# Two lists of expert tiles per layer instead of one

## The chip, the cores and the metric
One core of one Trainium2 chip runs the whole network in one launch. The metric is the device time in microseconds of one execution. All numbers are float32, except small 0/1 matrices in bfloat16.

## The reference
The input is 64 images. Each image is cut into 64 patches, which become 64 tokens of width 128; with the class token that is 65 tokens an image and 4160 in all. Then follow, cut to what matters:

```python
h = tok(x)                                   # patches @ W, class token, positions
h = h + L0_attn(layernorm(h))                # gated scan, projection, layernorm
h = h + L0_ffn(layernorm(h))                 # experts: 8, each token to its best 2
h = h + L1_attn_a(layernorm(h))              # 8 heads, masked
h = h + L1_ffn(layernorm(h))                 # attention, layernorm, 8 experts, best 1

# L0_ffn:  w = softmax(top2(logits));  out = sum_k w_k * (silu(h1) * h2) @ fc2[e_k]
# L1_ffn:  e = argmax(probs);          out = probs[e] * gelu(t @ W1[e]) @ W2[e]
```

Only the experts that a token chose are computed. So each layer sorts its tokens by expert first, and how many go to which expert is known only on the chip.

## The kernel before
**Groups.** The 4160 tokens are worked in 8 groups of 520 (8 images). The first stage takes a group through patch embedding, scan, normalisation and routing, as a pipeline over an index `i` in which group `g` is embedded at `i = g` and its routing settled at `i = g + 4`. TensorE, ScalarE (ACT), VectorE (DVE) and GpSimd (POOL) each run their own queue in order, and wait for each other by semaphores. The order within a step `i` is written out by hand in `p1_tensor`, `p1_scalar`, `p1_vector` and `p1_gpsimd`.

**Routing of a group.** VectorE picks the best experts (`choose`), TensorE counts how many earlier tokens went to the same expert (`rank`), and VectorE adds the running count of each expert, `next_row`, to give each token its place (`settle`, five steps a group). Each expert has a region of its own in a table in HBM, `slots0` or `slots1`. POOL writes the rows there by indirect DMA, line 815 in `scatter`: 104 rows a DMA, five DMAs a group for each choice, so ten a group in layer 0 and five in layer 1.

**The list.** After the last group, `route_vector` (lines 820 to 857) makes on VectorE the list of tiles: 72 tiles of 128 rows in layer 0 and 40 in layer 1, each with its expert (`tile_expert`) and first row (`tile_row`). ACT writes a tail of 128 empty rows behind each expert's last row (`write_tails`, line 865), so that the last tile of an expert reads valid rows.

**The experts.** SP (`experts_sync`) fetches for each tile the weights (line 911, 258 KB) and the rows (line 916), into rings of 8 buffers. It waits for the list, fetches eight weights, waits until all scatters and tails have landed, and fetches rows; from then on rows run three tiles behind weights in the same queue. For each tile TensorE turns the rows (line 951), multiplies by the first matrix (`up`, line 960, 8 matmuls in the profile's count) and by the second (`down`, line 968; 4 in layer 0, 8 in layer 1). In layer 0 ACT copies the turned rows (line 992) and applies silu (line 998), and VectorE makes the hidden layer (line 1023); in layer 1 VectorE copies the turned rows (line 1018) and ACT applies gelu (line 1004). VectorE adds the bias and weighs the result (lines 1034 to 1041), and POOL writes it to HBM by indirect DMA (line 938). TensorE's emission for tile `t` is: turn `t+2`, `up(t+1)`, `down(t)`. VectorE may reuse a result buffer only when the result of eight tiles before has been written.

**Layer 1** repeats this after two attentions (`attention_*`). Their last steps hold only the end of the last group's work and the routing of groups 5 to 7.

Of the kernel before, what the change touches and what calls it, by code (L numbers as in the profile page):

```python
# [11 lines left out]

# [12 lines left out]
D = 128  # L25
# [6 lines left out]
TP = 104  # L32
# [14 lines left out]
LAG = 3  # L47
HALF = GI // 2 * S
# [35 lines left out]
def build_program(nc, d):  # L84
    ctx = ExitStack()
    with ctx:  # L86
# [90 lines left out]
        peak, at = carve(at, D, (2, 2, 4))  # L177
# [5 lines left out]
        got, at = carve(at, TP, (2, 2, T, D))  # L183
        hb2, at = carve(at, TP, (2, T, D))
        yg, at = carve(at, TP, (T, D))
        assert at <= 2 * (KF + 1) * 512

# [8 lines left out]
        rt = []  # L196
        for _ in range(9):
            r, at = carve(at, TP, (NT, E))
            rt.append(r)
        rv = []  # L200
        for _ in range(8):
            r, at = carve(at, TP, (NT,))
            rv.append(r)
        re = []
        for _ in range(5):
            r, at = carve(at, TP, (E,))
            re.append(r)
# [3 lines left out]
        past_n, at = carve(at, 1, (4, max(NE)))  # L211

# [43 lines left out]
        s_scattered = sem("rows_scattered")  # L256
# [330 lines left out]
        def p1_vector(dve):  # L587
# [16 lines left out]
            def emit(i, par):  # L604
# [201 lines left out]
        def scatter(pool, layer, g, k, first=0, end=T):  # L806


            pool.wait_ge(rs[layer]["settled"], SETTLE * (g + 1))
            for t in range(g * T + first, g * T + end):  # L810
                if layer:
                    row = rowbuf[:, t, :]
                else:
                    row = second[:, g % 2, t - g * T, :] if k else rowbuf[:, t, D:ROW]
                pool.indirect_dma_start(out=d[f"slots{layer}"],  # L815
                                        out_offset=bass.IndirectOffsetOnAxis(ap=slot[:, k, t:t + 1], axis=0),
                                        in_=row, in_offset=None)\
                    .then_inc(s_second[g % 2] if k else s_scattered, 16)

        def route_vector(dve, layer):  # L820


            q = rs[layer]
            N = NE[layer]
            count = [0]

            def then(ins):
                count[0] += 1
                ins.then_inc(q["step"], 1)
                dve.wait_ge(q["step"], count[0])  # L830

            dve.wait_ge(q["settled"], SETTLE * G)
# [7 lines left out]
            then(dve.tensor_tensor_scan(re[1], ones[:, 0:E], re[0], 0.0, ALU.mult, ALU.add))  # L840

            ends = re[1][0:1, 0:E - 1].unsqueeze(1).broadcast_to([1, N, E - 1])
            then(dve.tensor_tensor(past[:, 0:N, 0:E - 1], ends,
                                   tile_no[:, 0:N].unsqueeze(2).broadcast_to([1, N, E - 1]), ALU.is_le))
            dve.tensor_tensor(past2[:, 0:N, 0:E - 1], past[:, 0:N, 0:E - 1],
                              re[0][0:1, 0:E - 1].unsqueeze(1).broadcast_to([1, N, E - 1]), ALU.mult)
            then(dve.tensor_reduce(past_n[:, 0, 0:N], past[:, 0:N, 0:E - 1], AX.X, ALU.add))
            dve.tensor_copy(tile_expert[:, 0:N], past_n[:, 0, 0:N])
            then(dve.tensor_reduce(past_n[:, 1, 0:N], past2[:, 0:N, 0:E - 1], AX.X, ALU.add))

            then(dve.tensor_tensor(past_n[:, 2, 0:N], tile_no[:, 0:N], past_n[:, 1, 0:N], ALU.subtract))
            then(dve.tensor_scalar(past_n[:, 3, 0:N], past_n[:, 2, 0:N], float(ET), None, ALU.mult))
            then(dve.scalar_tensor_tensor(out=past_n[:, 1, 0:N], in0=past_n[:, 0, 0:N], scalar=float(CAP),
                                          in1=past_n[:, 3, 0:N], op0=ALU.mult, op1=ALU.add))

            dve.tensor_tensor(tile_row[:, 0:N], past_n[:, 1, 0:N],
                              next_row[0:1, E - 1:E].broadcast_to([1, N]), ALU.min).then_inc(s_tiles, 1)

        def write_tails(act, layer):

            act.wait_ge(s_tail_rows, layer + 1)
            width = ROW if layer else D + 2
            for e in range(E):
                row = act.value_load(tail_row[0:1, e:e + 1])
                act.dma_start(d[f"slots{layer}"][bass.ds(row, ET), :], tails[:, layer, ROW - width:ROW]).then_inc(s_tails, 16)


# [33 lines left out]
        def experts_sync(sp, layer):  # L901
# [17 lines left out]
            sp.wait_ge(s_tiles, layer + 1)  # L919
            for t in range(RING):  # L920
                fetch(t)
            sp.wait_ge(s_scattered, 16 * NT * (layer + 1))
            for k in range(2):
                sp.wait_ge(s_second[k], 16 * T * G // 2)
            sp.wait_ge(s_tails, 16 * E * (layer + 1))
            for t in range(RING - LAG):
                fetch_rows(t)
            for t in range(RING, N + LAG):
                fetch_rows(t - LAG)
                if t < N:  # L930
                    fetch(t)

# [77 lines left out]
        def experts_vector(dve, layer):  # L1010
# [3 lines left out]
            def emit(t, r):  # L1014
                if layer == 1 and within(t + 2, layer):
# [392 lines left out]
        def attention_vector(dve):  # L1408
# [100 lines left out]
            for i in range(ATT_FIRST, ATT_END):  # L1509
                for m in range(4):  # L1510
# [10 lines left out]
                    if m == 0:  # L1521
# [117 lines left out]
        def _(pe):  # L1639
# [6 lines left out]
            pe.wait_ge(s_tiles, 2)  # L1646
# [4 lines left out]
        def _(act):  # L1651
# [10 lines left out]
            write_tails(act, 0)  # L1662
            experts_scalar(act, 0)
            attention_scalar(act)
            write_tails(act, 1)
# [3 lines left out]
        def _(dve):  # L1669
            p1_vector(dve)  # L1670
            route_vector(dve, 0)
# [5 lines left out]
            route_vector(dve, 1)  # L1677
# [118 lines left out]
```

## Time and profile before
| what | us |
|---|---|
| median of 3 runs | 924.09 |
| the runs | 924.09, 915.83, 925.03 |
| profiled execution, its own time | 928.27 |
| its span, first to last instruction | 926.3 |
| TensorE busy, matmuls | 722.2 |
| TensorE's mean granted clock | 0.882 |

Times in the profile are counted from the start of the span. PE is TensorE, PEld its weight loads, DVE VectorE, POOL GpSimd, SP the queue that only issues DMAs. A row of a timeline gives the start, the length, the engine, the line of the kernel, the operation, what it writes and reads, and in square brackets how long the engine had been idle before it and what ended that. PEclk is the granted clock of TensorE, where 1.00 is 2.4 GHz and 0.50 is 1.2 GHz.

### The profile page before, as it was taken

The numbers are of one execution on the slowest core, as the hardware profiler recorded it, in microseconds if no ns is written. First come the engines' busy times: TensorE is split into PE (matmuls) and PEld (weight loads), VectorE is DVE, ScalarE is ACT, GpSimd is POOL, SyncE is SP. The second block draws the span as 40 slices with busy tenths as digits, with TensorE's granted clock in tenths as the row PEclk, the third lists the DMA queues.
The fourth block names the chain that finished last, engine by engine and source line by source line (L and its number), as shares of the span: only waits on it lengthen the run. The fifth ranks groups of instructions, "written<-read, shape, count | busy, mean of one in ns | idle before, by whom it ended". The sixth has DMA issues, their size and how long they took to land. (4 is left out here: it accounts for less than half of the span.)

```text
span 926.3 us, 22632 instructions
## 1 busy us (share of the span) xinstructions
PE 722.2 (78%) x7296; PEld 534.3 (58%) x7297; DVE 599.3 (65%) x2121; ACT 381.6 (41%) x1039; POOL 390.2 (42%) x405
## 2 busy tenths in 40 slices
PE   4999988974207999982888888888888888419995
PEld 1455544543206888871565665666666666309995
DVE  0268989998634667674676666567888967524543
ACT  0112222211103455542766666666655663005552
POOL 0213677777672555552111112111325454743443
PEclk9999999995557999995899999899999998559998
DMA  9955556200054787844111300000000010177770
GB/s 371 369 223 209 221 228 238 81 22 23 26 154 140 220 226 219 222 121 95 25 25 29 133 2 2 2 2 4 2 2 26 18 34 26 42 213 206 222 227 33
DMA packets 58920, 108.46 MB, mean 117 GB/s; under 512 B 10003, under 2 KB 36035, under 8 KB 55627
## 3 DMA queue, kind: packets, MB, share of 16 engines
q1 hardware_dynamic: 46224, 86.67, 29.4%
q0 software_dynamic: 8064, 15.99, 5.4%
q10 hardware_dynamic: 4539, 4.60, 1.6%
q8 instruction: 54, 0.88, 0.4%
q14 instruction: 39, 0.32, 0.1%
HBM read 89.66 MB, written 17.55 MB: 116 GB/s over the span
## 5 line engine op out<-in xcount | busy, mean ns | idle before, releaser
L449 PE MATMUL ps<-arena,wp 128*128 128x512 f32 (+1 forms) x304 | 143.6, 616 | 12.7 <-DMA wp<-in_wp 12.7
L320 POOL TENSOR_SCALAR spread<-mv 104x5 f32<-104x5 f32 x40 | 14.9, 374 | 291.5 <-DVE mv L307 291.2
L960 PE MATMUL ps<-arena 128*128 128x128 f32 x896 | 123.6, 282 | 0.0
L960 PEld LDWEIGHTS ps<-arena 128*128 128x128 f32 x896 | 112.1, 197 | 1.6 <-issue 0.3
L968 PE MATMUL ps<-down_w,arena 128*128 x608 | 96.6, 293 | 7.5 <-issue 3.4
L449 PEld LDWEIGHTS ps<-arena,wp 128*128 128x128 f32 (+1 forms) x304 | 56.9, 197 | 75.3 <-issue 70.1
L938 POOL DMA_INDIRECT results<-arena,row_of x72 | 69.1, 960 | 69.5 <-DVE arena L1039 67.5
L815 POOL DMA_INDIRECT slots<-rowbuf,slot x80 | 84.6, 1058 | 32.6 <-issue 20.4
L968 PEld LDWEIGHTS ps<-down_w,arena 128*128 128x128 f32 x608 | 77.6, 192 | 17.2 <-issue 14.6
L951 PE MATMUL ps<-ident,arena 128*128 128x128 f32 x112 | 32.1, 287 | 45.4 <-DMA arena<-slots 44.6
L1344 ACT ACTIVATE arena<-ps,key_bias,frame 128x260 f32<-128x260 f32 x128 | 62.4, 569 | 12.0 <-PE ps L1199 11.9
L1023 DVE SCALAR_TENSOR_TENSOR arena<-ps,arena 128x128 f32<-128x128 f32 x144 | 43.8, 346 | 35.7 <-ACT arena L998 34.5
L1004 ACT ACTIVATE arena<-ps,arena 128x128 f32<-128x128 f32 x160 | 45.7, 368 | 47.0 <-PE ps L960 47.0
L998 ACT ACTIVATE arena<-ps,arena 128x128 f32<-128x128 f32 x144 | 45.1, 364 | 48.0 <-PE ps L960 48.0
L1307 ACT ACTIVATE arena<-ps 128x640 f32<-128x640 f32 x64 | 45.2, 707 | 44.3 <-PE ps L1149 32.8
L1430 DVE TENSOR_REDUCE arena<-ps 128x8 f32<-128x520 f32 x64 | 44.7, 698 | 29.0 <-PE ps L1136 28.3
L1034 DVE TENSOR_TENSOR arena<-ps,bias 128x128 f32<-128x128 f32 x112 | 32.7, 292 | 47.5 <-issue 47.3
L938 POOL DMA_INDIRECT stored_out<-arena,row_of x40 | 38.4, 960 | 56.7 <-DVE arena L1041 54.5
L325 POOL TENSOR_TENSOR rstd<-spread,halves 104x5 f32<-104x5 f32 x48 | 58.0, 1208 | 4.0
L1146 PE MATMUL ps<-ident,arena 128*128 128x128 f32 x256 | 44.2, 300 | 9.9 <-ACT arena L1329 9.7
L815 POOL DMA_INDIRECT slots<-second,slot x40 | 43.5, 1087 | 12.2 <-issue 12.2
L334 DVE TENSOR_SCALAR xn<-rowbuf,mv,rstd 104x128 f32<-104x128 f32 x120 | 45.3, 442 | 3.5 <-POOL rstd L325 3.5
(196 smaller groups left out, 1477.2 us busy)
## 6 DMA issues: line engine op xcount, KB each, us to landing
arena<-in_xa SPq DMA_DIRECT2D x24, 1536.0 KB, 9.5
arena<-in_up SPq DMA_DIRECT2D x112, 258.0 KB, 3.1
arena<-slots SPq DMA_DIRECT2D x40, 129.0 KB
arena<-slots SPq DMA_DIRECT2D x72, 65.0 KB
arena<-results SPq DMA_DIRECT2D x16, 260.0 KB
down_w<-in_down SPq DMA_DIRECT2D x1, 2048.0 KB, 9.3
slots<-rowbuf,slot POOLq DMA_INDIRECT x80
wp<-in_wp ACTq DMA_DIRECT2D x3, 384.0 KB, 17.4
```

What stands on the lines that cost most here:

```text
L325: pool.tensor_tensor(rstd[:, :], spread[:, :], halves[:, :], ALU.pow).then_inc(q["rstd_ready"], 1)
L334: last = dve.tensor_scalar(dst[:, t, :], src[:, t, :], mv[:, t, 0:1], rstd[:, t:t + 1], ALU.subtract, ALU.mult)
L449: last = pe.matmul(ps[:, par, :], wp[0:rows_n, c, :], xs[0:rows_n, par, c, :], start=(c == 0), stop=(c == KF))
L815: pool.indirect_dma_start(out=d[f"slots{layer}"], out_offset=bass.IndirectOffsetOnAxis(ap=slot[:, k, t:t + 1], axis=0), in_=row, in_offset ...
L938: pool.indirect_dma_start(out=d["out"] if layer else d["results0"], out_offset=bass.IndirectOffsetOnAxis(ap=row_of[:, r:r + 1], axis=0), i ...
L960: last = pe.matmul(ps[:, bank + r % 2, at * ET:(at + 1) * ET], up_w[:, r, f * D:(f + 1) * D], rowsT[:, r % 2, :], start=True, stop=True)
L968: last = pe.matmul(ps[:, 4 + r % 2, 0:D], hid[:, r % 2, c, :], down_w[:, bass.ds(e, 1), c, :].squeeze(1), start=(c == 0), stop=(c == U - 1))
L998: last = act.activation(silu_h[:, r1 % 2, c * ET:(c + 1) * ET], ps[:, r1 % 2, c * ET:(c + 1) * ET], ACT.Silu, bias=up_w[:, r1, 4 * D + c:4 ...
L1004: last = act.activation(hid[:, r1 % 2, c, :], ps[:, r1 % 2, c * ET:(c + 1) * ET], ACT.Gelu_apprx_tanh, bias=up_w[:, r1, 4 * D + c:4 * D + ...
L1307: act.activation(probT[:, n % 2, :, :].rearrange("p j s -> p (j s)"), ps[:, 4:6, :].rearrange("p a n -> p (a n)")[:, 0:5 * D], ACT.Copy)\
L1344: last = act.activation(keys4[:, ub, 4 * h:4 * h + 4, x, :], ps[:, bank, 0:HALF].rearrange("p (a s) -> p a s", s=S), ACT.Identity, bias=ke ...
L1430: dve.tensor_reduce(peak[:, n % 2, :, :], s, AX.X, ALU.max).then_inc(q["peak_ready"], 1)
```

## The change
Each layer now has two lists. The first is made when the first `CUT` groups are settled (6 of 8 in layer 0, 5 of 8 in layer 1). It holds `FIRST` tiles (24 and 12) which are already full of rows, by rounding each expert's count down to whole tiles. The second list holds all the rest (48 and 28 tiles), by rounding up and leaving out the tiles used; the number of tiles stays 72 and 40. `first_tiles` stands in VectorE's queue at step 9 of the first stage, just ahead of the last use of line 334 there, and at step 17 of the attention, before the routing's line 334 of that step. `last_tiles` stands in VectorE's expert work, ahead of its part of step `t = 0` (`LIST_AT`).

SP waits for the first list and the scatters of the first groups, and fetches weights and rows at once. The scatters of the other groups have a semaphore of their own. Ahead of the rows of tile `FIRST`, SP waits for those, for the second rows and for the tails. The eight tails are written by SP itself instead of ACT, behind the weights of tile 10 (layer 0) and of tile 8 (layer 1).

Since the weights of layer 1 now arrive while the attention runs, `got` moves to the part of the arena that the weight ring uses, and `peak` becomes a tensor of its own.

```diff
+CUT = (6, 5)
+FIRST = (24, 12)
+TAILS_AT = (10, 8)
+LIST_AT = (0, 0)
...
                     norm_stats(dve, n_out, ht, 2 * g + 2)
+                    if i == CUT[0] + 3:
+                        dve.wait_ge(rs[0]["settled"], SETTLE * CUT[0])
+                        first_tiles(dve, 0)
...
-                    .then_inc(s_second[g % 2] if k else s_scattered, 16)
+                    .then_inc(s_second[g % 2] if k else s_early if g < CUT[layer] else s_scattered, 16)
...
-        def route_vector(dve, layer):
+        def tiles_of(dve, layer, ends, jump, n):
+            then = functools.partial(listed, dve, layer)
+            then(dve.tensor_tensor(past[:, 0:n, 0:E - 1], ends[0:1, 0:E - 1].unsqueeze(1).broadcast_to([1, n, E - 1]),
+                                   tile_no[:, 0:n].unsqueeze(2).broadcast_to([1, n, E - 1]), ALU.is_le))
+            dve.tensor_tensor(past2[:, 0:n, 0:E - 1], past[:, 0:n, 0:E - 1],
+                              jump[0:1, 0:E - 1].unsqueeze(1).broadcast_to([1, n, E - 1]), ALU.mult)
+            then(dve.tensor_reduce(past_n[:, 0, 0:n], past[:, 0:n, 0:E - 1], AX.X, ALU.add))
+            dve.tensor_scalar(past_n[:, 2, 0:n], tile_no[:, 0:n], float(ET), None, ALU.mult)
+            then(dve.tensor_reduce(past_n[:, 1, 0:n], past2[:, 0:n, 0:E - 1], AX.X, ALU.add))
+        def first_tiles(dve, layer):
+            n = FIRST[layer]
+            then(dve.tensor_tensor(re[4], next_row[:, :], regions[:, :], ALU.subtract))
+            then(dve.tensor_scalar(counted_i[:, 0, :], re[4], 0.0, None, ALU.add))
+            then(dve.tensor_single_scalar(counted_i[:, 1, :], counted_i[:, 0, :], ET.bit_length() - 1,
+                                          ALU.arith_shift_right))
+            then(dve.tensor_copy(re[0], counted_i[:, 1, :]))
+            dve.tensor_scalar(re[5], re[0], -float(ET), float(CAP), ALU.mult, ALU.add)
+            then(dve.tensor_tensor_scan(re[1], ones[:, 0:E], re[0], 0.0, ALU.mult, ALU.add))
+            tiles_of(dve, layer, re[1], re[5], n)
+            dve.tensor_copy(tile_expert[:, 0:n], past_n[:, 0, 0:n])
+            dve.tensor_tensor(tile_row[:, 0:n], past_n[:, 1, 0:n], past_n[:, 2, 0:n], ALU.add).then_inc(s_tiles, 1)
+            then(dve.tensor_tensor(re[2], re[0], re[1], ALU.subtract))
+            then(dve.tensor_scalar(re[3], re[2], float(n), 0.0, ALU.add, ALU.max))
+            then(dve.tensor_tensor(used, re[3], re[0], ALU.min))
+        def last_tiles(dve, layer):
+            first, n = FIRST[layer], NE[layer] - FIRST[layer]
+            dve.wait_ge(rs[layer]["settled"], SETTLE * G)
+            dve.tensor_copy(tail_row[:, :], next_row[0:1, :]).then_inc(s_tail_rows, 1)
...
+            then(dve.tensor_tensor(re[3], re[0], used, ALU.subtract))
+            dve.tensor_scalar(re[5], re[2], float(ET), float(CAP), ALU.mult, ALU.add)
+            then(dve.tensor_tensor_scan(re[1], ones[:, 0:E], re[3], 0.0, ALU.mult, ALU.add))
+            dve.tensor_scalar(re[4], used, float(ET), None, ALU.mult)
+            tiles_of(dve, layer, re[1], re[5], n)
...
-            sp.wait_ge(s_tiles, layer + 1)
+            first = FIRST[layer]
+            sp.wait_ge(s_tiles, 2 * layer + 1)
             for t in range(RING):
                 fetch(t)
-            sp.wait_ge(s_scattered, 16 * NT * (layer + 1))
-            for k in range(2):
-                sp.wait_ge(s_second[k], 16 * T * G // 2)
-            sp.wait_ge(s_tails, 16 * E * (layer + 1))
+            sp.wait_ge(s_early, 16 * T * sum(CUT[:layer + 1]))
+            if layer == 0:
+                for k in range(2):
+                    sp.wait_ge(s_second[k], 16 * T * ((CUT[0] + 1 - k) // 2))
             for t in range(RING - LAG):
                 fetch_rows(t)
             for t in range(RING, N + LAG):
+                if t - LAG == first:
+                    sp.wait_ge(s_scattered, 16 * T * (G * (layer + 1) - sum(CUT[:layer + 1])))
+                    for k in range(2):
+                        sp.wait_ge(s_second[k], 16 * T * G // 2)
+                    sp.wait_ge(s_tails, 16 * E * (layer + 1))
                 fetch_rows(t - LAG)
+                if t == first:
+                    sp.wait_ge(s_tiles, 2 * layer + 2)
                 if t < N:
                     fetch(t)
+                if t == TAILS_AT[layer]:
+                    sp.wait_ge(s_tail_rows, layer + 1)
+                    for e in range(E):
+                        write_tail(e)
...
             def emit(t, r):
+                if isinstance(t, int) and t == LIST_AT[layer]:
+                    last_tiles(dve, layer)
...
+                        if i == CUT[1] + G + 4:
+                            dve.wait_ge(rs[1]["settled"], SETTLE * CUT[1])
+                            first_tiles(dve, 1)
...
             p1_scalar(act)
-            write_tails(act, 0)
             experts_scalar(act, 0)
```

## Rows read from the trace of the kernel before
**Rows 1.** The page's 40 slices of the span: busy tenths of TensorE.
```profile
PE   4999988974207999982888888888888888419995
```
**Rows 2.** Busy time by stage: stretch, length, engines, granted clock, DMA share, GB/s.
```profile
262.00:283.00 21.00, 0.00 (x0) 0.00 (x0) 3.67 (x10) 1.49 (x2) 13.27 (x14) 0.50 0.54 166
320.00:340.00 20.00, 19.00 (x148) 17.26 (x147) 14.00 (x56) 10.21 (x35) 11.08 (x12) 1.00 0.81 223
812.00:825.00 13.00, 0.00 (x0) 0.00 (x0) 3.69 (x17) 1.49 (x2) 9.19 (x9) 0.50 0.83 248
```
**Rows 3.** Timeline of the gap in layer 0, 249 to 284 us.
```profile
249.88 1.37 DVE L334 TENSOR_SCALAR xf<-rowbuf,mv,rstd 104x128 f32<-104x128 f32 x5 [4.59 <-POOL rstd L325]
...
258.83 0.19 ACT L511 ACTIVATE second<-gap 104x5 f32<-104x5 f32 x1
258.84 0.58 PE L780 MATMUL ps<-chosen,onesb 104*104 104x40 bf16 x5
...
260.82 0.16 DVE L833 CAST tail_row<-next_row 1x8 int32<-1x8 f32 x1
...
261.65 6.29 ACTq L865 DMA_DIRECT2D slots<-tails  x8
...
265.69 0.22 DVE L856 TENSOR_TENSOR tile_row<-arena,next_row 1x72 int32<-1x72 f32 x1
...
266.76 6.11 SPq L911 DMA_DIRECT2D arena<-in_up  x8
...
267.97 1.28 ACT L986 ACT_TABLE_LOAD   x1 [8.94 <-issue]
...
277.86 0.99 POOL L815 DMA_INDIRECT slots<-second,slot  x1 [0.30 <-issue]
281.29 4.40 SPq L916 DMA_DIRECT2D arena<-slots  x6
...
283.42 0.98 PE L951 MATMUL ps<-ident,arena 128*128 128x128 f32 x2 [24.01 <-DMA arena<-slots]
```
**Rows 4.** Timeline of the first tiles of layer 0, 283 to 298 us.
```profile
283.91 0.28 ACT L992 ACTIVATE arena<-ps 128x128 f32<-128x128 f32 x1 [14.44 <-PE ps L951]
...
288.99 0.61 DVE L1023 SCALAR_TENSOR_TENSOR arena<-ps,arena 128x128 f32<-128x128 f32 x2 [1.23 <-ACT arena L998]
...
290.35 0.29 DVE L1039 TENSOR_SCALAR arena<-arena 128x128 f32<-128x128 f32 x1
...
292.20 0.33 SPq L916 DMA_DIRECT2D arena<-slots  x1
...
297.48 0.27 PE L951 MATMUL ps<-ident,arena 128*128 128x128 f32 x1
```
**Rows 5.** Timeline of the gap and the first tiles of layer 1.
```profile
798.88 1.37 DVE L334 TENSOR_SCALAR xf<-y,mv,rstd 104x128 f32<-104x128 f32 x5 [5.54 <-POOL rstd L325]
...
810.34 0.57 PE L780 MATMUL ps<-chosen,onesb 104*104 104x40 bf16 x5
...
812.16 0.19 DVE L833 CAST tail_row<-next_row 1x8 int32<-1x8 f32 x1
...
815.88 0.19 DVE L856 TENSOR_TENSOR tile_row<-arena,next_row 1x40 int32<-1x40 f32 x1
...
831.91 0.29 DVE L1018 COPY arena<-ps 128x128 f32<-128x128 f32 x1 [15.84 <-PE ps L951]
...
836.50 0.33 SPq L916 DMA_DIRECT2D arena<-slots  x1
...
843.49 0.27 PE L951 MATMUL ps<-ident,arena 128*128 128x128 f32 x1
```
**Rows 6.** The chain that ended last: start, us, what; the last scatter's landing.
```profile
822.80 5.76 DMA slots<-rowbuf,slot
```
**Rows 7.** The page's costliest groups: line, operation, count, busy and mean ns, idle before.
```profile
L938 POOL DMA_INDIRECT results<-arena,row_of x72 | 69.1, 960 | 69.5 <-DVE arena L1039 67.5
```
**Rows 8.** The table's writers: duration of one in ns, least, median and most.
```profile
L815 POOL DMA_INDIRECT slots<-rowbuf,slot x80: 992/998/1626, 105.2 to 822.8; - x80
```

More of the change, by code:

```diff
@@ L13 @@
+import functools
 from contextlib import ExitStack
@@ L182, in build_program @@
         total, at = carve(at, TP, (T,))
-        got, at = carve(at, TP, (2, 2, T, D))
         hb2, at = carve(at, TP, (2, T, D))
         yg, at = carve(at, TP, (T, D))
+        assert at <= 2 * (KF + 1) * 512 - RING * UPN
+        got, at = carve(at, TP, (2, 2, T, D))
         assert at <= 2 * (KF + 1) * 512
+        peak = sb("peak", [D, 2, 2, 4])
         at = 0
@@ L194, in build_program @@
         rows_out, at = carve(at, ET, (RING, D))
[L196 to L203, printed above, removed]
         re = []
-        for _ in range(5):
+        for _ in range(6):
             r, at = carve(at, TP, (E,))
@@ L211, in build_program @@
         past_n, at = carve(at, 1, (4, max(NE)))
+        used, at = carve(at, TP, (E,))
         tokT = sb("tokT", [D, GI, S])
@@ L255, in build_program @@
         s_tail_rows = sem("tail_places_ready")
-        s_scattered = sem("rows_scattered")
+        s_early = sem("first_groups_scattered")
+        s_scattered = sem("last_groups_scattered")
         s_experts = sem("expert_constants_loaded")
@@ new lines, in build_program, with listed @@
+        list_step = [0, 0]
+        def listed(dve, layer, ins):
+            list_step[layer] += 1
+            ins.then_inc(rs[layer]["step"], 1)
+            dve.wait_ge(rs[layer]["step"], list_step[layer])
+        def tiles_of(dve, layer, ends, jump, n):
[7 more added lines that the diff above has]
+            then(dve.tensor_reduce(past_n[:, 1, 0:n], past2[:, 0:n, 0:E - 1], AX.X, ALU.add))
@@ new lines, in first_tiles @@
+        def first_tiles(dve, layer):
+            then = functools.partial(listed, dve, layer)
+            n = FIRST[layer]
+            assert n <= (TOP[layer] * CUT[layer] * GT - E * (ET - 1)) // ET
+            then(dve.tensor_tensor(re[4], next_row[:, :], regions[:, :], ALU.subtract))
[11 more added lines that the diff above has]
+            then(dve.tensor_tensor(used, re[3], re[0], ALU.min))
@@ L833, in route_vector @@
+        def last_tiles(dve, layer):
+            then = functools.partial(listed, dve, layer)
+            first, n = FIRST[layer], NE[layer] - FIRST[layer]
+            dve.wait_ge(rs[layer]["settled"], SETTLE * G)
             dve.tensor_copy(tail_row[:, :], next_row[0:1, :]).then_inc(s_tail_rows, 1)
@@ L839, in route_vector @@
             then(dve.tensor_copy(re[0], counted_i[:, 1, :]))
[L840 to L865, printed above, removed]
+            dve.tensor_tensor(re[2][:, 0:E - 1], used[:, 1:E], re[0][:, 0:E - 1], ALU.subtract)
@@ new lines, in last_tiles @@
+            then(dve.tensor_tensor(re[3], re[0], used, ALU.subtract))
[3 more added lines that the diff above has]
+            tiles_of(dve, layer, re[1], re[5], n)
+            dve.tensor_copy(tile_expert[:, first:first + n], past_n[:, 0, 0:n])
+            then(dve.scalar_tensor_tensor(out=past_n[:, 3, 0:n], in0=past_n[:, 1, 0:n], scalar=re[4][0:1, 0:1],
+                                          in1=past_n[:, 2, 0:n], op0=ALU.add, op1=ALU.add))
@@ L869, in build_program @@
+            dve.tensor_tensor(tile_row[:, first:first + n], past_n[:, 3, 0:n],
+                              next_row[0:1, E - 1:E].broadcast_to([1, n]), ALU.min).then_inc(s_tiles, 1)
         ex = {n: sem("ex_" + n) for n in ("rows_turned", "rowsT_ready", "up_mm", "silu_ready", "hid_ready", "down_mm",
@@ L917, in fetch_rows, with write_tail @@
                     .then_inc(rows_at[t % RING], 16)
-            sp.wait_ge(s_tiles, layer + 1)
+            def write_tail(e):
+                row = sp.value_load(tail_row[0:1, e:e + 1])
+                sp.dma_start(d[f"slots{layer}"][bass.ds(row, ET), :], tails[:, layer, ROW - width:ROW]).then_inc(s_tails, 16)
+            first = FIRST[layer]
+            sp.wait_ge(s_tiles, 2 * layer + 1)
             for t in range(RING):
                 fetch(t)
-            sp.wait_ge(s_scattered, 16 * NT * (layer + 1))
-            for k in range(2):
-                sp.wait_ge(s_second[k], 16 * T * G // 2)
-            sp.wait_ge(s_tails, 16 * E * (layer + 1))
+            sp.wait_ge(s_early, 16 * T * sum(CUT[:layer + 1]))
+            if layer == 0:
+                for k in range(2):
+                    sp.wait_ge(s_second[k], 16 * T * ((CUT[0] + 1 - k) // 2))
             for t in range(RING - LAG):
@@ L1645, in _ @@
             attention_tensor(pe)
-            pe.wait_ge(s_tiles, 2)
+            pe.wait_ge(s_tiles, 3)
             pe.wait_ge(s_experts, 64)
@@ L1670, in _ @@
             p1_vector(dve)
-            route_vector(dve, 0)
             dve.wait_ge(s_experts, 32)
```

11 lines of the change are left out of this document (removed).

## The prediction
> **What bounds the kernel now.** I read the slices of the span first. TensorE is nearly full except at a few places, and the change touches two of them, slices 10 to 13 and 35 to 36 [rows 1]. Then the busy times by stage: from 262 to 283 us TensorE has no instruction at all, nor from 812 to 825; in the expert stage that follows it is 95% busy at the full clock, 148 matmuls in 20 us, which at 13 matmuls a tile is 1.76 us a tile [rows 2]. So the expert tiles are bound by TensorE, and time can be won only by starting them earlier.
>
> The timeline of the first gap shows what ends last [rows 3]. TensorE ends the ranking of group 7 at 259.42 and next works at 283.42, released by the DMA that brings rows. VectorE makes the list from 260.82 to 265.91. POOL scatters group 6, then group 7, one DMA each 1.30 us, until 278.85; the tails (ACT, from 261.65) and the weights (SP, from 266.76) are ready well before. Only when the last scatter has landed does SP fetch rows, at 281.29. The POOL queue is what the 24 us wait for. The second gap has the same order: TensorE ends ranking at 810.91, VectorE ends its list at 816.07 [rows 5], and the last scatter, issued at 822.80, takes 5.76 us to land [rows 6].
>
> **Part 1, the early list.** `first_tiles` is put into VectorE's queue where VectorE waits for POOL anyway: 4.59 us before line 334 in layer 0, 5.54 in layer 1 [rows 3, 5]. The full list takes 5.1 us over 72 tiles (504 elements in four of its instructions) and 3.9 over 40 [rows 3, 5]. Over 24 and 12 tiles I get about 4.0 and 3.6 by that slope with three more small instructions. The private copies of names in on-chip memory that move (`peak`, `got`) cost no instruction. Both lists fit; cost 0. If they did not, what follows on VectorE is the normalisation that feeds the last ranking, so each microsecond over is a microsecond lost; bounds 0 and 1.
>
> SP gets the early list near 249 in layer 0. Eight weight fetches take 6.1 us (to 255), then rows follow; the first lands 2.1 us after its issue (281.29 to 283.4) [rows 3], so about 257.5, before TensorE is free at 259.42. POOL has scattered group 5 by then, since the value that ends VectorE's wait at 249.88 comes behind those scatters. Layer 1 the same: list near 797, weights to some 804, rows near 807, TensorE free at 810.91. The early rows are on time; bound 4 us late for both layers together.
>
> **Part 2, the start of the tiles, layer 0.** TensorE can turn tile 0 at 259.5. ACT is free at 259.02, because the tails have left its queue; a table load (1.28) and a dummy instruction (0.2) bring it to 260.6, where it copies tile 0. Before, that copy was at 283.91 [rows 3, 4]: 23.3 us earlier. But VectorE runs `last_tiles` after the hidden layer of tile 0 and ahead of that of tile 1. Over 48 tiles (336 elements) with three more instructions I estimate 4.8 us, between the two measured lists. Shifted by 23.3, tile 0's hidden layer ends at 264.5, so tile 1's starts near 269.3 instead of 288.99 [rows 4]: 19.7 earlier. Waiting for it on TensorE is the down product of tile 1; TensorE fills part of the time with the next up product. List cost 3.6, bounds 0 and 4.8.
>
> **Part 3, the tails on SP.** Eight register loads and DMAs move from ACT, where they lay in the gap, to SP's queue, at 0.81 us each by the rows' fetches (6 in 4.40) or 0.85 by ACT's own (8 in 6.29) [rows 3]: 6.5 us. In layer 0 they stand ahead of the fetch of rows of tile 8. That fetch was issued at 292.20 and its tile turned at 297.48, a lead of 5.3 [rows 4]; with 2.1 to 3 for the landing the slack is about 2.8. So TensorE waits 6.5 - 2.8 = 3.7 us. SP needs 1.62 us a tile against 1.76, so it keeps up afterwards and the loss comes once. Layer 0: 19.7 - 3.7 = **16.0**. In layer 1 they stand ahead of tile 6: lead 843.49 - 836.50 = 7.0 [rows 5], slack 4.5, loss **2.0**. Bounds for both layers: 0, if a wait on TensorE hides it, and 13, if there is no slack at all.
>
> **Part 4, layer 1.** VectorE is free at 812.2 and copies tile 0 at 812.3 instead of 831.91 [rows 5]: 19.6 earlier. Here the list (about 4 us over 28 tiles) comes ahead of the copy of tile 2, while TensorE does two up products and one down product at the half clock, so it costs 0; bound 2. Layer 1: 19.6 - 2.0 = **17.6**.
>
> **Part 5, what is late next.** POOL still scatters group 7 until 278.85, and the results of tile 0 wait behind that. VectorE's output of tile 8 needs them landed. It ended at 290.35 for tile 0 [rows 4]; eight tiles later and 16 us earlier is 288. POOL has them out by 279.8 (0.96 each [rows 7]) and landed by 285.6 even with 5.76 to land: cost 0, slack 2.4 to 6, and the cover is gone if a scatter takes longer beside the expert work. The new waits in SP's queue ahead of the rows of tile 24 (12 in layer 1), behind which all later fetches stand, come near 300 and 830, after the scatters and tails that they wait for. The clock: at the gap it is at 0.50 and in the stage at 1.00 [rows 2], before as after, so I put 0; a second drop in a wait costs at most 3 a layer.
>
> **The sum.** 16.0 + 17.6 = 33.6 us. Against the profiled execution, 928.27 (span 926.3), that is 894.7; this execution lies 4.2 above the median 924.09, and against the median it is 890.5. I take **890**.
>
> **The rivals.**
> *More of it covered* (0.13): neither tails nor list are felt. Gain 23.3 + 19.6 = 42.9, so 881. Against it: the lead of 5.3 is shorter than 6.5.
> *Less of it covered* (0.17): tails, list, late rows and a clock drop each near their upper bound, gain 22 to 27, near 900. For it: SP has only 0.14 us a tile to spare.
> *VectorE holds POOL up* (0.04). Now 14 scatters of layer 0 (from 260.74 on) and 8 of layer 1 run beside expert work. In that stage VectorE is busy 14.0 of 20 us [rows 2]; if POOL moved only in the other 30%, a scatter of 1.0 would take 3.3, with 0.3 issue 3.6. Loss 22 x (3.6 - 1.3) less a slack of 4 in each layer, 42.6, so 924 + 9 = 933. Against it: result scatters beside the same work take 0.96 on average [rows 7], and scatters beside the busy VectorE of the routing 1.63 at most [rows 8]; even 1.93 with issue would cost only 6.
> The Trainium skill (SBUF - State Buffer, section "SBUF: two separate sides") says that a VectorE instruction in a two-port mode locks GpSimd out of the port by which it writes DMA descriptors, and gives some 3.1 us for a DMA that takes 0.62 alone. By that figure a scatter would come every 3.4 us and the gain would be gone. The 0.96 of the rows speaks against that strength here.
> *Scatters one at a time* (0.03), the case that is plainly slower: under the weights' traffic each scatter starts only when the one before has landed, 5.76 us [rows 6]. Loss 22 x 4.46 - 8 = 90, less 33.6: 980. It turns slower above a cadence of 3.2 us. Against it: in layer 1 POOL kept 1.30 while the DMA share was 0.83.
> *It doesn't do what it says* (0.03): the first rows still wait for the last groups, and the time stays near 924.
>
> **The numbers.** My case has 0.60. Between 880 and 904 lie it and its two neighbours, the bounds of list, tails, rows and clock, and the 9 us by which runs of before differ. Within 1% (about what a measurement can tell here) lie the last rival and half of the port case; slower, the other half and the queue case: faster 0.90, same 0.05, slower 0.05.
>
> **What would show it.** TensorE's hole after the last ranking, 24.0 us in layer 0, shrinks to 1 to 2 in both layers. Line 899's first fetch in each layer comes ahead of the last ranking. One VectorE block of 4 to 5 us stands between the first two hidden layers of layer 0, with TensorE short of work near it. One wait of 2 to 4 us for rows follows the tails, at tile 8 and tile 6. POOL's scatter mean stays below 1.2. I am wrong if a scatter takes over 2 us in the expert stage, if TensorE waits at tile 8 for results, or if the pace of 1.76 us a tile grows.

## The result and the profile after

The changed kernel takes 893.84 us (median of 4 runs, 888.51 to 896.0), beside 919.96 for the kernel before on the same chip (4 runs, 915.57 to 925.03). The ratio is 0.9687, 95% interval 0.9642 to 0.9732: a gain of 28.8 us (24.7 to 32.9) where I forecast 33.6. The two medians differ by 26.1, which lies inside that interval. The profiled execution took 888.51, its span 886.4.

The span is 39.9 us shorter than that of the profiled execution before, more than the medians say, so I cut both spans at the same four events: the end of the last ranking of layer 0, the last bias-add of its experts, the end of the last ranking of layer 1, the end of the span. In the changed kernel these are 258.52, 398.99, 784.87 and 886.4, in the kernel before 259.42, 415.94, 810.91 and 926.3.

| us | first stage | experts, layer 0 | attention | experts, layer 1 | span |
|---|---|---|---|---|---|
| before | 259.4 | 156.5 | 395.0 | 115.4 | 926.3 |
| before, again | 258.1 | 156.4 | 397.6 | 114.1 | 926.2 |
| changed | 258.5 | 140.5 | 385.9 | 101.5 | 886.4 |
| changed, again | 259.1 | 141.0 | 396.8 | 103.5 | 900.4 |
| changed, third | 259.4 | 140.6 | 397.1 | 103.3 | 900.4 |

The experts of layer 0 gain 15.7 us (means of 156.5 and 140.7), those of layer 1 gain 12.0 (114.8 and 102.8): 27.7 together, which agrees with the timed gain. The second execution of the changed kernel, 902.57 us, was a slow one, 1.6% above the fastest of its run; without it the gains are 15.9 and 12.3. The attention, to which the change adds only the first list of layer 1, differs by 11 us between executions of one and the same kernel.

The page's 40 slices of the changed kernel, TensorE's busy tenths:

```profile
PE   4999988984247999982888888888888888478995
```

Where [rows 1] had 2 0 7 in layer 0 and 4 1 9 in layer 1, there is 2 4 7 and 4 7 8: the empty slices are gone.

The timeline of the changed kernel from 244 to 288 us, layer 0:

```profile
244.24 0.14 DVE L849 TENSOR_TENSOR arena<-next_row,regions 104x8 f32<-104x8 f32 x1
...
247.34 0.17 DVE L862 TENSOR_TENSOR arena<-arena 104x8 f32<-104x8 f32 x1
...
247.71 6.24 SPq L930 DMA_DIRECT2D arena<-in_up  x8
...
249.00 1.37 DVE L334 TENSOR_SCALAR xf<-rowbuf,mv,rstd 104x128 f32<-104x128 f32 x5 [1.50 <-POOL rstd L325]
...
257.95 0.57 PE L783 MATMUL ps<-chosen,onesb 104*104 104x40 bf16 x5
...
258.60 1.06 PE L988 MATMUL ps<-ident,arena 128*128 128x128 f32 x2
...
262.79 0.61 DVE L1062 SCALAR_TENSOR_TENSOR arena<-ps,arena 128x128 f32<-128x128 f32 x2 [2.90 <-ACT arena L1035]
263.31 0.15 DVE L870 CAST tail_row<-next_row 1x8 int32<-1x8 f32 x1
...
267.32 0.20 DVE L885 TENSOR_TENSOR tile_row<-arena,next_row 1x48 int32<-1x48 f32 x1
267.45 0.59 DVE L1062 SCALAR_TENSOR_TENSOR arena<-ps,arena 128x128 f32<-128x128 f32 x2
...
268.47 0.74 PE L1005 MATMUL ps<-down_w,arena 128*128 x4 [2.09 <-DVE arena L1062]
...
270.74 6.19 SPq L940 DMA_DIRECT2D slots<-tails  x8
...
276.91 0.99 POOL L818 DMA_INDIRECT slots<-second,slot  x1 [0.30 <-issue]
...
277.55 0.35 SPq L935 DMA_DIRECT2D arena<-slots  x1
...
278.21 0.99 POOL L975 DMA_INDIRECT results<-arena,row_of  x1 [0.31 <-issue]
...
279.79 0.47 PE L988 MATMUL ps<-ident,arena 128*128 128x128 f32 x1 [2.64 <-DMA arena<-slots]
...
287.53 0.29 DVE L1073 TENSOR_TENSOR arena<-ps,bias 128x128 f32<-128x128 f32 x1 [0.40 <-issue]
```

One reads here, in order: the first list (244.24 to 247.5) inside a wait that falls from 4.59 [rows 3] to 1.50; the weights asked for 10 us ahead of the last ranking; TensorE turning rows at 258.60, straight behind the ranking, instead of 24.0 us later; the second list as one block (263.31 to 267.5) between the first two hidden layers, and TensorE's wait of 2.09 for the second; the tails on SP, and TensorE's wait of 2.64 for the rows of tile 8 behind them. The last row is the output of tile 8, which doesn't wait for POOL.

The same in layer 1 of the changed kernel, 767 to 806 us:

```profile
769.83 0.17 DVE L862 TENSOR_TENSOR arena<-arena 104x8 f32<-104x8 f32 x1
...
772.82 1.37 DVE L334 TENSOR_SCALAR xf<-y,mv,rstd 104x128 f32<-104x128 f32 x5 [2.82 <-POOL rstd L325]
...
784.30 0.57 PE L783 MATMUL ps<-chosen,onesb 104*104 104x40 bf16 x5
...
785.37 0.69 PE L988 MATMUL ps<-ident,arena 128*128 128x128 f32 x2 [0.49 <-DVE next_row L797]
...
789.84 0.33 SPq L930 DMA_DIRECT2D arena<-in_up  x1
...
790.91 6.89 SPq L940 DMA_DIRECT2D slots<-tails  x8
...
798.28 0.35 SPq L935 DMA_DIRECT2D arena<-slots  x1
...
801.87 0.47 PE L988 MATMUL ps<-ident,arena 128*128 128x128 f32 x1 [3.96 <-DMA arena<-slots]
802.13 1.91 PE L997 MATMUL ps<-arena 128*128 128x128 f32 x8
803.84 1.57 PE L1005 MATMUL ps<-down_w,arena 128*128 x8
...
805.35 1.06 PE L997 MATMUL ps<-arena 128*128 128x128 f32 x8
```

The wait at tile 6 is 3.96 us, and the up product behind it takes 1.91 instead of 1.06. The busy times of stretches show the clock (columns as in [rows 2]; the engines are TensorE, its weight loads, VectorE, ACT and POOL, each with its busy time and, in brackets, its instructions):

```profile
270.00:272.00 2.00, 2.00 (x12) 2.00 (x11) 0.75 (x3) 0.62 (x2) 1.39 (x3) 0.50 0.81 220
...
280.00:282.00 2.00, 2.00 (x11) 2.00 (x11) 0.00 (x0) 0.28 (x1) 1.43 (x2) 0.50 0.83 245
...
802.00:804.00 2.00, 2.00 (x10) 2.00 (x11) 0.29 (x1) 0.00 (x0) 0.66 (x1) 0.50 0.88 270
```

Each of the three waits is followed by a stretch at 1.2 GHz (0.50). From the page's costliest groups of the changed kernel, the answers to [rows 7] and [rows 8]:

```profile
L818 POOL DMA_INDIRECT slots<-rowbuf,slot x80 | 84.4, 1055 | 32.7 <-issue 20.4 <-DVE rowbuf L1598 5.9 <-DVE slot L806 5.2
...
L975 POOL DMA_INDIRECT results<-arena,row_of x72 | 68.7, 954 | 53.9 <-DVE arena L1078 50.0 <-issue 4.0
```

POOL's DMAs are as short as before: 954 ns beside the 960 of [rows 7], and 1055 beside the 1058 on the page of the kernel before.

### The profile page after: what moved, and what is told of

Read it like the earlier page. It is cut to its first block and busy times, and to the rows that moved or that the text cites. A ratio compares the mean times of both kernels' runs of the same rounds, so it can differ in the third digit from the quotient of the medians.

```text
span 886.4 us, 22672 instructions
## 1 busy us (share of the span) xinstructions
PE 716.3 (81%) x7296; PEld 529.9 (60%) x7297; DVE 602.3 (68%) x2159; ACT 380.7 (43%) x1039; POOL 389.1 (44%) x405
## 5 line engine op out<-in xcount | busy, mean ns | idle before, releaser
L997 PE MATMUL ps<-arena 128*128 128x128 f32 x896 | 126.8, 287 | 0.8 <-issue 0.4
L997 PEld LDWEIGHTS ps<-arena 128*128 128x128 f32 x896 | 115.3, 201 | 2.8 <-issue 1.6
L818 POOL DMA_INDIRECT slots<-rowbuf,slot x80 | 84.4, 1055 | 32.7 <-issue 20.4
L1005 PEld LDWEIGHTS ps<-down_w,arena 128*128 128x128 f32 x608 | 79.4, 195 | 18.4 <-issue 15.7
L1469 DVE TENSOR_REDUCE peak<-ps 128x8 f32<-128x520 f32 x64 | 44.7, 698 | 29.2 <-PE ps L1175 28.5
L1185 PE MATMUL ps<-ident,arena 128*128 128x128 f32 x256 | 43.1, 294 | 10.7 <-ACT arena L1368 10.5
L1472 DVE TENSOR_TENSOR arena<-ps,peak 128x520 f32<-128x520 f32 x64 | 44.8, 699 | 2.2
```

Of the source, the lines that this page charges most:

```text
L818: pool.indirect_dma_start(out=d[f"slots{layer}"], out_offset=bass.IndirectOffsetOnAxis(ap=slot[:, k, t:t + 1], axis=0), in_=row, in_offset ...
L997: last = pe.matmul(ps[:, bank + r % 2, at * ET:(at + 1) * ET], up_w[:, r, f * D:(f + 1) * D], rowsT[:, r % 2, :], start=True, stop=True)
L1005: last = pe.matmul(ps[:, 4 + r % 2, 0:D], hid[:, r % 2, c, :], down_w[:, bass.ds(e, 1), c, :].squeeze(1), start=(c == 0), stop=(c == U - 1))
L1472: dve.tensor_tensor(prob[:, n % 3, :, :].rearrange("p (r h) s -> p r h s", r=2), s, peak[:, n % 2, :, :].unsqueeze(3).broadcast_to([D, 2, ...
```

## Experiments

My theory after the result: the two lists do what they say; what is lost against my sum is the tails' place on SP's queue, above all in layer 1. Rivals: the attention became faster or slower through the change; the second list costs the time.

**1. The tails ahead of the weights of tile 8** in both layers. For that, `tail_row` is copied at the start of VectorE's expert work.

```diff
                 fetch_rows(t - LAG)
+                if t == RING:
+                    sp.wait_ge(s_tail_rows, layer + 1)
+                    for e in range(E):
+                        write_tail(e)
...
-                if t == TAILS_AT[layer]:
...
```

> The eight tails stay on SP, but go ahead of the weights of tile 8 in both layers, where SP's queue was empty for 4 us (layer 0) and 8 us (layer 1); VectorE gives their places first thing in its expert work. Theory (the tails hold up the rows behind them in SP's queue): TensorE's waits for rows at tile 8 of layer 0 (2.64 us) and at tile 6 of layer 1 (3.96 us) and the half clock after them go, 3.6 and some 6 us; time about 884, 9 to 10 below the changed kernel. Rival (the rows land late because the transfers of that stretch are too many, wherever the tails stand): the waits stay within 1 us of what they were, time near 894.

Measured: 882.7 us (3 rounds; before 921.04), ratio 0.9564 (0.9499 to 0.9629); stages 136.9 and 97.6. Layer 0 gains 3.8 against the mean of the changed kernel, layer 1 gains 5.2, as the theory has it; in layer 0 TensorE waits for no rows any more. The timeline of this version, the tails of layer 1 and TensorE's wait at tile 6:

```profile
793.86 6.54 SPq L939 DMA_DIRECT2D slots<-tails  x8
...
806.14 0.33 PE L987 MATMUL ps<-ident,arena 128*128 128x128 f32 x1 [1.25 <-DMA arena<-slots]
```

The last ranking ends at 791.82 here. So the tails go out 2.0 us behind it instead of 6.0 (790.91 less 784.87), and 1.25 us of the wait is left.

**2. The second list two steps earlier** in layer 0, on top of 1.

```diff
-LIST_AT = (0, 0)
+LIST_AT = (-2, 0)
```

> As the run with early tails, and in layer 0 the second list is made ahead of the hidden layer of tile 0 instead of tile 1, when VectorE idles for 2.9 us. Theory (the list costs as much as it holds tile 1 up on VectorE): tile 0's hidden layer 1.3 us later, tile 1's 2.7 earlier, TensorE's down product of tile 1 about 1 to 2.7 us earlier; time 881 to 883. Rival (TensorE at the half clock is the bound of these first tiles, the list costs nothing): no gain over the run with early tails, 884.

Measured: 885.4, ratio 0.9607 (0.9525 to 0.969); stages 136.7 and 97.5. Nothing gained, as the rival has it, but the half clock that it names is not what shows. The block only moves: the first down product now waits, and after it TensorE waits for rows.

```profile
265.10 0.71 PE L1004 MATMUL ps<-down_w,arena 128*128 x4 [1.71 <-DVE arena L1061]
...
271.74 0.33 PE L987 MATMUL ps<-ident,arena 128*128 128x128 f32 x1 [0.92 <-DMA arena<-slots]
```

**3. The change in layer 0 alone**: in layer 1 SP writes the tails and waits for all scatters ahead of the first rows.

```diff
-LIST_AT = (0, 0)
+LIST_AT = (0, -2)
...
+            if layer == 1:
+                sp.wait_ge(s_tail_rows, layer + 1)
+                for e in range(E):
+                    write_tail(e)
+                sp.wait_ge(s_scattered, 16 * T * (G * (layer + 1) - sum(CUT[:layer + 1])))
+                sp.wait_ge(s_tails, 16 * E * (layer + 1))
...
-                if t == TAILS_AT[layer]:
+                if layer == 0 and t == TAILS_AT[layer]:
```

> Only layer 0 keeps the early start. In layer 1 SP waits for all scatters and tails before it fetches rows of tile 0, as the kernel before did (both lists are still made, the second ahead of the tiles). Theory (the two layers' gains add, 16 and 14 us): 16 below the kernel before, some 904, and TensorE idle for about 20 us again after the last ranking of layer 1. Rival (part of what was gained came from the attention between, 9 us in the two profiles): the attention stage is 386 us long again and the time is nearer 895.

Measured: 908.3, ratio 0.9824 (0.9743 to 0.9904); stages 140.5 and 112.2. Layer 0 keeps its whole gain; layer 1 keeps 2.6 of it. The chain that ended last shows where these come from, the landing of the last scatter:

```profile
809.64 2.94 DMA slots<-rowbuf,slot
```

It takes 2.94 us instead of the 5.76 of [rows 6]. The weights are on the chip already, and in the hole the DMA share is 0.49 (798 to 815 us) instead of 0.74 (811 to 830 in the kernel before). That the lower traffic is why it lands sooner fits this, but no run isolates it. The gains add by stage. The attention of the profiled execution was a long one, 398.4, not the 386 of the rival.

**4. The changed kernel and the kernel before, again.**

> The changed kernel as it is, for a second profile. Theory (the 9 us by which its attention was shorter in the first profile is variation of the clock between executions, not the change): time 889 to 896, and the stretch from the last output of layer 0 to the last ranking of layer 1 lies anywhere from 386 to 395 us, longer where groups of layer 0's attention show a granted clock of 0.5 for some 3.5 us. Rival (the change shortened it): 386 us in every profile of kernels that have the change.

> The changed kernel itself once more, as the mark for the two others: stages 140.5 and 101.5 to 103.5, time 889 to 893, ratio 0.965 to 0.969.

> The kernel before once more, for a second profile. Theory: its expert stages are 156.5 and 115.4 us again, within 0.5, and what differs from its first profile, if anything, is the attention of layer 0 (395.0 in the first), which is not the change's. Rival: the expert stages themselves differ by some us between executions, and the gains read from them stage by stage (16.05 and 13.86) are no better than that.

Measured: 890.8, ratio 0.9653 (0.9594 to 0.9711); 897.74 beside 926.7, ratio 0.9693 (0.9637 to 0.9749); one run of the kernel before at 928.17. Their stages stand in the table above. The third run missed the 889 to 893 I had expected, but not its ratio. The expert stages return within 0.6 us in layer 0 and 2 in layer 1 (1.3 in the kernel before, where I had allowed 0.5); the attention doesn't: 385.9, 396.8, 397.1. So some 10 us of the first span's difference were the execution's. The profiles show what differs. In the attention of layer 0, a matmul behind the same wait, in the timeline of the kernel before and in that of the changed kernel:

```profile
496.12 1.76 PE L1203 MATMUL ps<-mats,xT 128*64 128x64 f32 x32 [1.26 <-ACT arena L1348]
```

```profile
477.70 1.15 PE L1242 MATMUL ps<-mats,xT 128*64 128x64 f32 x32 [1.26 <-ACT arena L1387]
```

And the busy times just behind it, in the same order:

```profile
497.00:499.00 2.00, 2.00 (x51) 1.71 (x48) 0.63 (x4) 1.06 (x2) 0.00 (x0) 0.50 0.03 8
```

```profile
479.00:481.00 2.00, 2.00 (x52) 1.56 (x42) 0.67 (x3) 1.82 (x4) 0.00 (x0) 1.00 0.00 0
```

The same wait of 1.26 us is followed by a clock of 0.50 in one execution and of 1.00 in the other. A unit of this attention takes 20.5 us with the slow stretch and 19.0 without, so it costs 1.5. Of the seven units with this wait, five have it in this profile of before and all seven in the second; in the changed kernel none has it in the first profile and all seven in the second and the third. So one kernel differs from itself by seven times 1.5 us. The Trainium skill (TensorE: Matmul & The Clock Gate, Part 1) says that one and the same kernel has 6, 11 or 14 slow matmuls at its start, from run to run. These rows agree that the number varies, here in the middle of the span.

**5. The tails twice**: eight more writes of the same size right behind the eight.

```diff
-                    sp.wait_ge(s_tails, 16 * E * (layer + 1))
+                    sp.wait_ge(s_tails, 32 * E * (layer + 1))
...
                     for e in range(E):
                         write_tail(e)
+                    for e in range(E):
+                        write_again(e)
```

> The changed kernel with SyncE writing eight more DMAs of the same size right behind the eight tails, in both layers (their data goes to rows of the other layer's slots that nobody reads any more or that are written over later); the rows that wait for the tails wait for these too. Theory: the tails stand on the path with their whole issue time, so eight more cost eight times the spacing seen in the changed kernel: 8 x 0.81 = 6.5 us in layer 0 (stage 147.0 instead of 140.5) and 8 x 0.94 = 7.5 us in layer 1 (stage 109.0 instead of 101.5), together 14: about 905 us where the changed kernel has 891. Rival: what layer 1 lost beyond my forecast came from the landing of the rows and the slow clock behind the wait, not from the number of writes; then eight more writes, issued while the tiles fetched before are still being worked on, cost under 3 us a layer and the time stays under 897.

Measured: 903.74 (3 rounds, beside 897.74 for the changed kernel), ratio 0.979 (0.9727 to 0.9853); stages 146.7 and 107.6, that is 6.0 and 4.8 above the means of the changed kernel. Layer 0 is near the theory (6.5). Layer 1 lies between theory (7.5) and rival (under 3). Its timeline:

```profile
797.23 6.77 SPq L940 DMA_DIRECT2D slots<-tails  x8
804.48 6.16 SPq L944 DMA_DIRECT2D slots<-tails  x8
...
811.11 0.35 SPq L935 DMA_DIRECT2D arena<-slots  x1
...
813.30 0.47 PE L995 MATMUL ps<-ident,arena 128*128 128x128 f32 x1 [8.87 <-DMA arena<-slots]
```

The rows of tile 6 go out 13.9 us behind the first tail instead of 7.4 (6.5 more, 0.81 each), but land in 2.2 us instead of 3.6. So in the changed kernel landing was slow too, by 1.4 us, and here it was not.

**6. Early tails again.**

> The version with the tails written ahead of the weights of tile 8 in both layers, once more, in more rounds and beside the changed kernel. Theory (the tails cost 3.6 us in layer 0 and about 5 in layer 1, and written earlier they cost little): stages 137 and 97.5, time 882 to 884, ratio to the kernel before 0.957 to 0.960. Rival (the first measurement was luck of the attention stage, whose length differs by some 10 us between executions): no better than the changed kernel, 890, ratio 0.967.

Measured on the chip of the third run of the changed kernel: 886.3, ratio 0.9586 (0.953 to 0.9641) beside 0.9693 (0.9637 to 0.9749); stages 136.2 and 97.3. By stage it is 4.4 and 6.0 better, by the ratios 9.9 us (0.0107 of 926.7; the two intervals just touch). The theory holds by the stages.

**7. The second list in seven portions**, one ahead of each of the steps t = 0 to 6 of layer 0, on top of 1. (`last_tiles` becomes a generator.)

```diff
-                if isinstance(t, int) and t == LIST_AT[layer]:
-                    last_tiles(dve, layer)
+                if layer == 1 and isinstance(t, int) and t == LIST_AT[layer]:
+                    for _ in last_tiles(dve, layer):
+                        pass
+                if layer == 0 and isinstance(t, int) and 0 <= t < RING:
+                    next(parts, None)
```

> The version with the early tails, and the second list of layer 0 cut into seven portions of at most three quarters of a microsecond, one ahead of VectorE's part of each of the steps t = 0 to 6, instead of all of it at t = 0. VectorE idles some 0.4 us a tile there (busy 14.0 of 20 us, tiles of 1.76). Theory (Part 2: the list of layer 0 costs about 3.6 us, since one block of 4.2 us delays the second hidden layer): the stage of layer 0 falls from 136.5 to about 133, the time to about 880, ratio 0.953 to 0.956. Rival (moving the list two steps ahead gave nothing, so it lies beside something else that holds the first tiles: weights, rows or the slow clock): stage 136 or more, no change. Layer 1 stays at 97.4.

Measured: 883.67, ratio 0.9571 (0.9517 to 0.9626); stages 136.5 and 99.4. The rival is right: the second down product comes 2.3 us earlier (7.72 instead of 9.98 behind the last ranking), and by tile 10 the lead is gone (26.83 instead of 26.42; both pairs beside experiment 6). On the way TensorE waits 0.95 us for the rows of tile 6, and VectorE at tile 8 for the result of tile 0:

```profile
282.54 0.16 DVE L1092 TENSOR_TENSOR row_of<-arena,dump 128x1 int32<-128x1 f32 x1 [0.93 <-DMA results<-arena,row_of]
```

Layer 1, which this edit leaves as it was, took 99.4 instead of 97.4: its tails held SP's queue longer (7.61 us, 6.54 in 1), and TensorE waited 2.50 at tile 6 instead of 1.25.

**8. The rows of eight tiles, not five, ahead of the tails**, on top of 7.

```diff
-            for t in range(RING - LAG):
+            for t in range(RING):
                 fetch_rows(t)
...
-                fetch_rows(t - LAG)
+                if t - LAG >= RING:
+                    fetch_rows(t - LAG)
```

> The same as the version with the list in portions, and SyncE fetches the rows of eight tiles, not five, ahead of the tails and the further weights in both layers. Theory (what is left of the tails is their place ahead of the rows of tile 6, where TensorE still waited 1.25 us in layer 1): that wait goes, the stage of layer 1 falls from 97.4 to about 96, layer 0 stays or gains up to 1; time about 879. Rival: the wait only moves to tile 8, whose rows now come behind the tails and three weights; then nothing is gained.

> The version with the rows of eight tiles first once more, as the mark for the other on the same chip: stages 135.7 and 95.8, time 883 to 885, ratio 0.955 to 0.957.

Measured: 884.03, ratio 0.9558 (0.9507 to 0.9609); again 886.16, ratio 0.958 (0.9529 to 0.963); stages 135.7 and 95.8, 136.0 and 95.8. In layer 1 the wait at tile 6 is gone, as the theory has it, and 0.22 us or nothing is left at tile 8, the rival's place. In layer 0 the second run has the rival's wait there, 1.42, the first has none. What stays in both is VectorE's wait at tile 8, as in experiment 7, here in the timeline of the first run:

```profile
278.21 0.99 POOL L993 DMA_INDIRECT results<-arena,row_of  x1 [0.31 <-DVE arena L1099]
...
281.83 0.16 DVE L1093 TENSOR_TENSOR row_of<-arena,dump 128x1 int32<-128x1 f32 x1 [0.77 <-DMA results<-arena,row_of]
...
282.69 0.29 DVE L1094 TENSOR_TENSOR arena<-ps,bias 128x128 f32<-128x128 f32 x1 [0.70 <-issue]
```

The result of tile 0 goes out behind POOL's last scatter, lands 3.5 us later, and VectorE needs it for tile 8.

**9. The results of tiles 0 to 5 between the last five scatters**, on top of 8.

```diff
-                    scatter(pool, 0, i - 4, 1)
+                    if i == G + 3:
+                        result(pool, 0, 0)
+                        for t in range(T):
+                            result(pool, 0, t + 1)
+                            scatter(pool, 0, i - 4, 1, t, t + 1)
+                    else:
+                        scatter(pool, 0, i - 4, 1)
```

> The version with the rows of eight tiles first, with one thing more: on POOL's queue in layer 0 the results of tiles 0 to 5 are written between the last five scatters of group 7 instead of behind them. In that version VectorE waits at tile 8 for the result of tile 0 (issued at 278.21, behind the last scatter, and landed 3.5 us later). Theory (the first expert tiles of layer 0 run into POOL's queue, which is why taking the list out of the way gave under 1 us): the wait at tile 8 goes, and the start that the list in portions had won (tile 1 of down 2.4 us earlier) is kept, so the stage of layer 0 falls from 135.7 to 133 or 134; time about 881. Rival: the pace after the start is VectorE's own (1.85 us a tile up to tile 9), the wait was short beside it, and the stage stays at 135.5 or more. Against the theory it would also be if the scatters, now ending near 285, came too late for tile 24. Layer 1 stays at 95.8.

Measured: 879.29, ratio 0.9521 (0.9457 to 0.9584); stages 136.5 and 95.4. VectorE's wait is gone, but layer 0 gains nothing. TensorE now waits at tile 8 for rows, as in the second run of 8, behind tails that took 7.72 us:

```profile
262.80 7.72 SPq L963 DMA_DIRECT2D slots<-tails  x8
...
276.78 0.33 PE L1015 MATMUL ps<-ident,arena 128*128 128x128 f32 x1 [1.81 <-DMA arena<-slots]
```

The theory falls for the sum, not for the mechanism. I don't claim this version as better than 8: the intervals overlap, the expert stages are the same, and its attention was a short one (387.7). All versions with early tails (0.952 to 0.961) lie below the three ratios of the changed kernel (0.965 to 0.969).

## Why the prediction was right, and where it was off

**The bound and the empty stretches.** Right. The tiles keep their pace: in layer 0 the seventh down product comes 16.8 us earlier than before and the last 16.95.

**Part 1, the early list.** Right at cost 0: it takes 3.3 and 2.8 us (I had 4.0 and 3.6), all inside VectorE's waits, and the rows of tile 0 were there first. The fetch that the prediction looks for at line 899 stands at line 930 of this kernel.

**Part 2, the start of layer 0.** Right. Measured from the last ranking, to take the first stage out, the first down product comes 23.5 us earlier (I had 23.3), the sixth 19.5 (19.7): the second list costs 4.0 there (3.6). But it isn't time that can be had back. Experiments 2, 7, 8 and 9 took its block out of the way and gained about 1 us at most, because waits for SP's rows and for POOL's first result, of 0.8 to 1.8 us, took its place.

**Part 3, the tails.** Right in layer 0: 3.6 us (19.5 less 15.9 at the seventh product) beside 3.7, with a wait of 2.64 and a stretch at the half clock. How near these two terms came is partly luck. At the eighth product the tails cost 3.6, 5.3 and 3.7 in the three executions, and the list 2.8 instead of 4.0 where the tails cost 5.3: their sum is firmer than the split.

**This is the step that failed, in layer 1.** I had 2.0: 6.5 of writes less a slack of 4.5. Measured from the last ranking, the fourth down product is still 19.8 us earlier than before, as Part 4 has it (19.6), the fifth 14.6: 5.2 lost at one tile, and 6.0 by the end (19.8 less 13.8). Three terms of it were too small. The tails and their register loads held the queue some 7.6 us, not 6.5 (to 798.28 from 790.7, where the rows would have gone: an estimate from the weights at 789.84 and the 0.85 from one fetch to the next behind the tails). The rows behind them landed in 3.6, not 2.5. With these two the 2.0 becomes 4.2, and the wait is 3.96.

And the clock, which I put at 0 with a bound of 3 a layer, costs most of the other 2.0: an up product of 1.91 instead of 1.06 and a down product of 1.57 instead of 1.06, together 1.4; the turn of tile 6, 0.47 instead of 0.27, adds 0.2, and the last 0.4 I did not place. In the second and the third execution the loss is 7.6 and 7.5, with waits of 4.34 and 3.95 and both products at 1.91. Experiment 8, where no rows of the first eight tiles stand behind the tails, gives the total another way: 101.5 less 95.8 is 5.7, and 7.0 against the mean of 102.8.

**Part 4.** Its 17.6 came out as 12.0 (13.9 in the first profile). Without the tails it would be right: 19.6 against 114.8 less 95.8 = 19.0.

**Part 5, what is late next.** Right for the changed kernel: the result of tile 0 lands near 281.7 (278.21 and 3.5), tile 8 needs it at 286.97, a slack of 5. With early tails, where tile 8 comes earlier, that cover was gone: VectorE waited 0.33, 0.93 and 0.77 in experiments 6, 7 and 8.

**The rivals.** More of it covered: no, tails and list are both felt. Less of it covered: partly, in the tails and the clock of layer 1. *VectorE holds POOL up* and *scatters one at a time*: refuted by one view, POOL's queue. Beside the expert work it issues a scatter every 1.30 us (276.91, then a result at 278.21), the same as before, and of those that it issues there, in the first profile, none takes over 1.06 us. The Trainium skill (SBUF - State Buffer, section "SBUF: two separate sides") gives 3.1 us for a DMA of POOL that overlaps a VectorE copy. VectorE's work here is a mixture of instructions, and nothing near that shows.

**The sum.** 33.6 forecast, 28.8 timed, 27.7 by stages: layer 0 16.0 and 15.7, layer 1 17.6 and 12.0. That the profiled execution took 888.51, so near the 890, is luck: its attention was the short one.

## What to carry to other kernels

Work that is moved into a queue which only keeps pace (1.62 of 1.76 us a tile here) costs its whole length less the slack once, so put it where nothing behind it is due yet. Price it with the slower issue and landing under its own traffic and with TensorE's slow clock behind the wait: in layer 1 these made 2.0 into 6.0 to 7.6. And before taking a visible block off the path, look for the next two waits behind it: here the waits in three queues stood within 2 us of each other, and taking them away one after the other gave about 1 us.

## What the chip showed that I had not expected

The length of a wait alone doesn't tell whether the clock falls. In layer 0 the list's wait of 2.09 us is followed by 1.2 GHz (270 to 272, above); in experiment 6 the same block makes TensorE wait 3.03 us and the clock stays at 1.00. What TensorE did before differs: from 262 to 266 it had a mean granted clock of 0.82 in experiment 6 and of 0.55 in the first profile of the changed kernel. The busy times of experiment 6, ahead of the wait and behind it:

```profile
262.00:266.00 4.00, 3.50 (x23) 3.12 (x21) 2.99 (x14) 2.12 (x8) 3.21 (x5) 0.82 0.43 112
...
268.00:270.00 2.00, 1.44 (x13) 1.44 (x13) 1.35 (x7) 0.28 (x1) 1.69 (x2) 1.00 0.63 146
```

But that difference need not be there. In the second execution of the changed kernel this wait is 2.96 us long and the clock stays, in the third it is 2.92 and the clock falls, and the mean from 262 to 266 was 0.77 and 0.74. The busy times behind it, in this order:

```profile
271.00:274.00 3.00, 2.72 (x24) 2.54 (x24) 2.21 (x9) 1.55 (x6) 2.36 (x3) 1.00 0.80 214
```

```profile
271.00:274.00 3.00, 3.00 (x16) 3.00 (x15) 2.01 (x7) 0.91 (x3) 2.09 (x4) 0.50 0.83 238
```

What decides it stays open; between executions it moves the attention of this kernel by 10 us, about as much as the tails cost.
